# Third attention as one stream of groups of four heads, with its exponential in two instructions and its masks ahead of the scores

**Profile.** How to read it: one execution, slowest core, us unless ns; L and a number is a source line. 1 busy time by engine, 2 the same in 40 slices (tenths; PEclk the granted TensorE clock), 3 DMA queues, 4 the chain that set the end, 5 groups by cost and what they waited for, 6 DMA issues and landing times.

```text
span 1083.2 us, 39645 instructions
## 1 busy us (share of the span) xinstructions
PE 855.8 (79%) x16359; PEld 544.3 (50%) x16359; DVE 674.9 (62%) x2314; ACT 494.8 (46%) x1987; POOL 391.7 (36%) x473
## 2 busy tenths in 40 slices
PE   3778777788989786969688796967766899999717
PEld 3444443344545464546455464645444567667506
DVE  5644544756434576676667676666766567667573
ACT  2423333456531465656565465655555435435201
POOL 0476550454316294674829285670020000000000
PEclk9999999959899898999999899999999899999768
DMA  8000000400000000000000000000200000000101
GB/s 258 6 1 1 2 1 1 145 2 2 1 20 8 6 6 11 4 14 4 14 4 13 4 4 13 5 14 4 51 34 4 2 1 0 0 0 0 40 0 39
DMA packets 32519, 20.00 MB, mean 18 GB/s; under 512 B 23136, under 2 KB 29280, under 8 KB 32352
## 3 DMA queue, kind: packets, MB, share of 16 engines
q1 hardware_dynamic: 27168, 17.04, 5.6%
q10 hardware_dynamic: 5184, 0.59, 0.4%
HBM read 14.47 MB, written 1.05 MB: 14 GB/s over the span
## 4 chain that ended last, share of the span: by engine, by line
PE 59%; DVE 23%; ACT 7%; issue 6%; POOL 0%; DMA 0%; ACTq 0%; DVEq 0%; POOLq 0%
PE banks L1378 15%; PE banks L1325 5%; PE banks L322 4%; DVE work L1661 4%; DVE gate_r L1657 4%; DVE h_ring L1675 3%; PE banks L1348 3%; ACT nzh L1507 3%; DVE pre_n L1666 3%; PE banks L1690 3%; PE banks L307 3%; PE banks L336 2%; PE banks L551 2%; PE banks L523 2%; PE banks L975 2%
## 5 line engine op out<-in xcount | busy, mean ns | idle before, releaser
L1378 PE MATMUL banks<-w_qkv,h_ring 128*4 128x64 f32 x12288 | 228.1, 223 | 111.0 <-DVE h_ring L1675 98.2
L1378 PEld LDWEIGHTS banks<-w_qkv,h_ring 128*4 128x4 f32 x12288 | 178.5, 89 | 214.4 <-DVE h_ring L1675 197.2
L1498 ACT ACTIVATE banks<-gate_r 128x8 f32<-128x8 f32 x256 | 46.2, 180 | 182.0 <-DVE gate_r L1657 182.0
L307 PE MATMUL banks<-zero 128*128 128x512 bf16 x360 | 113.0, 395 | 2.0 <-PE banks L461 2.0
L1657 DVE STREAM_TRANSPOSE gate_r<-banks 128x64 f32<-128x64 f32 x256 | 64.0, 250 | 79.3 <-PE banks L1378 75.5
L1661 DVE STREAM_TRANSPOSE work<-banks 128x64 f32<-128x64 f32 x256 | 76.6, 299 | 2.9 <-PE banks L1378 2.6
L1675 DVE TENSOR_TENSOR_SCAN h_ring<-banks,nzh 128x24 f32<-128x24 f32 x256 | 52.9, 207 | 32.4 <-ACT nzh L1507 0.8
L1666 DVE TENSOR_TENSOR_SCAN pre_n<-banks,work 128x16 f32<-128x16 f32 x256 | 48.7, 190 | 26.9 <-DVE work L1661 0.9
L1668 DVE STREAM_TRANSPOSE banks<-gate_z 128x64 f32<-128x64 f32 x256 | 60.4, 236 | 6.0 <-ACT gate_z L1503 4.8
L1532 POOL TENSOR_TENSOR work<-work 128x512 f32<-128x512 f32 x14 | 17.8, 1271 | 125.1 <-ACT work L1435 125.1
L1503 ACT ACTIVATE gate_z<-banks 128x64 f32<-128x64 f32 x256 | 57.1, 223 | 11.0 <-PE banks L1378 10.6
(11 more groups left out here) (394 smaller groups left out, 1820.2 us busy)
## 6 DMA issues: line engine op xcount, KB each, us to landing
big<-in_x SPq DMA_DIRECT2D x1, 1024.0 KB, 5.8
w_gate<-in_L_ffn_w_gate SPq DMA_DIRECT2D x1, 1024.0 KB, 5.0
shared<-in_L_ffn_w_down SPq DMA_DIRECT2D x1, 1024.0 KB, 7.6
w_gate<-in_L_ffn_W SPq DMA_DIRECT2D x1, 1024.0 KB, 7.0
shared<-in_L_ffn_W SPq DMA_DIRECT2D x1, 1024.0 KB, 6.6
out_x<-big SPq DMA_DIRECT2D x4, 256.0 KB, 2.2
w_qkv<-in_L_cond_W_qkv SPq DMA_DIRECT2D x1, 768.0 KB, 7.0
w_qkv<-in_L_attn_W_qkv SPq DMA_DIRECT2D x1, 768.0 KB, 8.7
```

What stands on the lines that cost most here:

```text
L307: nc.tensor.matmul(bank[:, :], zero16[:, 0:P], zero16[:, :], start=True, stop=True, skip_group_check=True)
L1378: mm = nc.tensor.matmul(bank[32 * j:32 * j + B, 0:64], h_col(t, c), w_hh[:, c, g, :].rearrange("p (m n) -> p m n", m=KC)[:, :, 32 * j:32 * ...
```

**Timings so far.**

| | us |
|---|---|
| median of 3 runs (1087.1 to 1097.12) | 1093.78 |
| profiled execution | 1084.97 |
| its span, first to last instruction | 1083.2 |
| PE busy in the span | 855.8 (79%) |
| DVE busy | 674.9 (62%) |
| ACT busy | 494.8 (46%) |
| POOL busy | 391.7 (36%) |

**Computes.**

```
q, k, v = split(x @ w_qkv)              # 16 heads of 16
q, k = rotary(q), rotary(k)             # x1*c - x2*s, x2*c + x1*s
scores = q @ k.T / sqrt(16)             # (4, 16, 256, 256)
scores = where(tril, scores, -inf)
out = softmax(scores) @ v
x = x + out.reshape(b, t, 256) @ w_o
```

**Patch.** The four loops become one unrolled stream of 16 groups, in the form of the first attention, made causal.

- **Groups on row quarters.** `kz` goes; the keys lie in `c_kT`, one buffer for four heads. Tile 0 of the queries has its scores in columns 0 to 127 of a bank and tile 1 in columns 128 to 383 (`AT`).
- **Masks ahead.** Before the scores of a group, eight bf16 matmuls open the columns of the diagonal with -1e30; the scores add to them. Those of banks 0 and 1 wait for the first exponential of the group before, those of banks 2 and 3 for the second. `by_key` does the same with operands swapped, ahead of its wait for the copied queries.
- **Largest** in two instructions, tile 1 first; `rows_again` transposes tile 1 after the first and tile 0 after the second. The exponential has no bias and is two instructions of two banks, 768 columns each.
- **The batch's ends move into the stream.** q and k of the next batch after group 0's `by_key` and in group 1; v in group 2; its head transposes in group 3 and in group 0 of the next; the output's transposes, normalising and projection of the batch before in groups 1 to 3. Nothing is projected for a fifth batch.
- **Engines.** The rotation of batches 1 to 3 is POOL's (`rope`, from `raw`, which ACT copies out of PSUM); batch 0's stays on DVE. `hist` moves to `probs_b` and is read by the matmuls in place, so `aT` goes. `w_2` is loaded after `e_dn`, a wait inside the GRU's stage.

```diff
+        AT = (slice(0, P), slice(P, 3 * P))
+        def rope(op, b, t, x, done):
...
+            op.tensor_tensor(z[:, :, :, 0:HD // 2], x[:, :, :, HD // 2:HD], table(HD, HD + HD // 2), ALU.mult)
+            op.tensor_tensor(z[:, :, :, HD // 2:HD], x[:, :, :, 0:HD // 2], table(HD + HD // 2, 2 * HD), ALU.mult)
+            done(op.tensor_tensor(y, x, table(0, HD), ALU.mult))
+            return op.tensor_tensor(c_qkp[b % 2][:, t, :, 0:HD], turned[:, 0, :].rearrange("p (h e) -> p h e", e=HD),
+                                    turned[:, 1, :].rearrange("p (h e) -> p h e", e=HD), ALU.add).then_inc(c_rot, 1)
...
+            def scores(G):
...
+                for n in range(2):
+                    if G:
+                        pe.wait_ge(c_e, 2 * G - 1 + n)
+                    for j in (2 * n, 2 * n + 1):
+                        for t in range(ST):
+                            nc.tensor.matmul(bank[j][:, AT[t].stop - P:AT[t].stop], ident16[:, :], later16[:, :], start=(t == 0), stop=False, skip_group_check=True)
+                for t in range(ST):
+                    for j in range(4):
+                        r = slice(32 * j, 32 * j + 32)
+                        mm = nc.tensor.matmul(bank[j][:, AT[t]], c_qT[b % 2][r, g, t * P:(t + 1) * P], c_kT[b % 2][r, g, 0:P * (t + 1)],
+                                              start=False, stop=True, skip_group_check=True)
+                mm.then_inc(c_s, 1)
...
+                for n, t in enumerate((1, 0)):
+                    pe.wait_ge(c_m, 2 * G + n + 1)
+                    mm = nc.tensor.transpose(pR[:, t * P:(t + 1) * P], c_qkp[b % 2][:, t, 4 * g:4 * g + 4, :].rearrange("p h e -> p (h e)"), ident)
+                mm.then_inc(c_r, 1)
...
+            def by_key(G):
+                b, g = divmod(G, 4)
+                for t in range(ST):
+                    for j in range(4):
+                        nc.tensor.matmul(bank[j][:, AT[t].stop - P:AT[t].stop], later16[:, :], ident16[:, :], start=(t == 0), stop=False, skip_group_check=True)
+                pe.wait_ge(c_re, G + 1)
+                for t in range(ST):
+                    for k in range(t + 1):
+                        for j in range(4):
+                            r = slice(32 * j, 32 * j + 32)
+                            o = AT[t].start + k * P
+                            mm = nc.tensor.matmul(bank[j][:, o:o + P], c_kT[b % 2][r, g, k * P:(k + 1) * P], c_qR[G % 2][r, t * P:(t + 1) * P],
+                                                  start=False, stop=True, skip_group_check=True)
+                mm.then_inc(c_k, 1)
...
-            with pe.Fori(0, B) as i:
-                keep_warm(6, pT[0])
-                pe.wait_ge(rd_act, i + 14)
-                pe.wait_ge(rd_dve, i + 14)
-                head_rows(pe, i)
-                pe.wait_ge(s_vcp, i + 1)
-                attn_pe(pe, i, ahead=lambda t: project(i + 2, t))
-                out_proj(pe, i, w_out3)
-                end_round(pe, s_proj, i + 1, rd_pe)
...
+            v_in(0)
+            keep_warm(10, bank[0])
+            pe.wait_ge(c_vc, 1)
+            for t in range(ST):
+                pe.wait_ge(c_rot, t + 1)
...
+                else:
+                    head_tile(pR, 0, 0, 1, 0)
+                    head_tile(pO, 0, 1, 1, 0)
+                    keep_warm(6, bank[0])
+            keep_warm(3, bank[0])
+            for G in range(4 * B):
+                b, g = divmod(G, 4)
+                scores(G)
+                if g == 0 and b:
+                    heads_in(b, 0, 1)
+                    heads_in(b, 1, 1)
+                if g == 1 and b + 1 < B:
+                    qk_in(b + 1, 1)
+                if g == 2 and b:
+                    out_rows(b - 1, 1)
+                if g == 3 and b + 1 < B:
+                    heads_in(b + 1, 0, 0)
+                    heads_in(b + 1, 1, 0)
+                if G:
+                    values(G - 1)
+                rows_again(G)
+                by_key(G)
+                if g == 0 and b + 1 < B:
+                    qk_in(b + 1, 0)
+                if g == 1 and b:
+                    out_rows(b - 1, 0)
+                if g == 2 and b + 1 < B:
+                    v_in(b + 1)
+                if g == 2 and b:
+                    out_cols(b - 1)
+                if g == 3 and b:
+                    projected(b - 1)
...
+                for j in (slice(0, 2), slice(2, 4)):
+                    nc.scalar.activation(c_p[G % 2][:, j, :], quad_c[:, j, 0:3 * P], ACT.Exp).then_inc(c_e, 1)
...
+                for t in (1, 0):
+                    nc.vector.tensor_reduce(c_qkp[b % 2][:, t, 4 * g:4 * g + 4, HD], quad_c[:, :, AT[t]], AX.X, ALU.max, negate=True).then_inc(c_m, 1)
...
-            next_round(sp, 18)
+            sp.wait_ge(e_dn, 2 * TILES)
```

More of the change, by code:

```diff
@@ L1689, in project, with head_tile @@
                     for k in range(KC):
-                        mm = nc.tensor.matmul(o, aT[:, k, t * P:(t + 1) * P], w_qkv3[:, k, w0:w1],
+                        mm = nc.tensor.matmul((pY if b else pO)[:, t * D:(t + 1) * D], tokens(b, t, k), w_qkv3[:, k, 2 * D:3 * D],
                                               start=(k == 0), stop=(k == KC - 1), skip_group_check=True)
-                mm.then_inc(s_qkv3, 1)
+                mm.then_inc(c_qkv, 1)
+            def head_tile(out, b, side, half, t):
+                for c in range(2):
+                    h0 = side * NH + 4 * (2 * half + c)
+                    mm = nc.tensor.transpose(out[:, c * S + t * P:c * S + (t + 1) * P], c_qkp[b % 2][:, t, h0:h0 + 4, :].rearrange("p h e -> p (h e)"), ident)
+                return mm
@@ new lines, in values @@
+            def values(G):
+                b, g = divmod(G, 4)
+                pe.wait_ge(c_e, 2 * G + 2)
+                if g == 0:
+                    pe.wait_ge(c_vc, b + 1)
+                if g % 2 == 0 and G:
+                    pe.wait_ge(c_oqc, G // 2)
+                if G == 0:
+                    pe.wait_ge(c_tc, 2)
+                for k in range(ST):
+                    for j in range(4):
+                        o = (g % 2) * S
+                        mm = nc.tensor.matmul(pO[32 * j:32 * j + 32, o + k * P:o + S], c_vs[b % 2][:, k, 4 * g + j, :],
+                                              c_p[G % 2][:, j, k * S:S + k * P], start=(k == 0), stop=(k == ST - 1), skip_group_check=True)
+                mm.then_inc(c_v, 1)
@@ new lines, in out_rows @@
+            def out_rows(b, t):
+                pe.wait_ge(c_oqc, 2 * b + 2)
+                if b + 2 < B:
+                    pe.wait_ge(c_qc, 2 * b + 3 + t)
+                elif b + 1 < B:
+                    pe.wait_ge(c_tc, 4 * b + 5 + t)
+                else:
+                    pe.wait_ge(c_x, b)
+                for g in range(4):
+                    mm = nc.tensor.transpose((pX, pY)[t][:, g * P:(g + 1) * P], oq[:, g, t * P:(t + 1) * P], ident)
+                mm.then_inc(c_ot, 1)
@@ new lines, in v_out, with heads_out @@
+            def v_out(b):
+                act.wait_ge(c_qkv, 3 * b + 3)
+                if b >= 2:
+                    act.wait_ge(c_v, 4 * b - 4)
+                nc.scalar.copy(c_vs[b % 2][:, :, :, 0:HD], (pY if b else pO)[:, :].rearrange("p (t h e) -> p t h e", t=ST, e=HD)).then_inc(c_vc, 1)
+            def heads_out(b, side, half, src):
+                act.wait_ge(c_t, 4 * b + 2 * half + side + 1)
+                if b >= 2 and half == 0:
+                    act.wait_ge(c_k, 4 * b - 4)
+                nc.scalar.copy((c_qT, c_kT)[side][b % 2][:, 2 * half:2 * half + 2, :].rearrange("p g s -> p (g s)"), src[:, :]).then_inc(c_tc, 1)
@@ new lines, in block_sums @@
+            def block_sums(b):
+                v.wait_ge(c_x, b + 1)
+                chain.done(nc.vector.tensor_reduce(brT[:, :, b * NBLK:(b + 1) * NBLK], xT[:, :, b * S:(b + 1) * S].rearrange("p c (n s) -> p c n s", n=NBLK), AX.X, ALU.add))
+            next_round(v, 14)
+            for t in range(ST):
+                v.wait_ge(c_qkv, t + 1)
+                if t:
+                    v.wait_ge(c_rot, t)
+                rope(nc.vector, 0, t, (pX, pY)[t][:, :], chain.done)
+            for half in range(2):
+                v.wait_ge(c_t, 2 * half + 1)
+                nc.vector.tensor_copy(c_qT[0][:, 2 * half:2 * half + 2, :].rearrange("p g s -> p (g s)"), (pX, pR)[half][:, :]).then_inc(c_td, 1)
@@ new lines, in phase5_dve @@
+            for G in range(4 * B):
+                b, g = divmod(G, 4)
+                top(G)
+                rows_out(G)
+                if g == 0 and b >= 2:
+                    block_sums(b - 2)
+                if g == 2 and b:
+                    out_normalised(b - 1, 1)
+                if g == 1 and b:
+                    out_normalised(b - 1, 0)
+                if g == 3 and b:
+                    projected_out(b - 1)
+            block_sums(B - 2)
+            for t in range(ST):
+                out_normalised(B - 1, t)
@@ L1775, in phase6_pe @@
+            projected_out(B - 1)
```

(3 more changed lines are left out.)

390 lines of the change are left out of this document (185 added, 205 removed).

**Outcome.** Faster: a run takes 2.6% less time than it did.

The changed kernel takes 1062.18 us in the median of 4 runs (1061.37 to 1065.38), the one before 1091.18 in the same comparison (4 runs, 1087.10 to 1097.12): a ratio of 0.9736, 95% interval 0.9681 to 0.979. That is 29.0 us less where 22.3 were forecast. The profiled execution took 1065.38 us with a span of 1063.6, against 1084.97 and 1083.2.

The account below looks back on a forecast made before the run. The third attention was taken as PE-bound with serial batch ends; 15.6 + 1.6 + 102.8 + 11.0 + 3.9 + 10.35 = 145.2 us against 167.5, so 1093.78 - 22.3 = 1071.5 us, range 1056 to 1085.

Parts of the forecast that it names:

- Head 15.6: Third attention's start, from the last history copy to the first mask: 15.6 us, ended by zero matmuls and transposes.
- First masks and scores 1.6: First group's masks, set-up change and scores on PE: 0.45 + 0.15 + 1.0 = 1.6 us.
- The ring 6.85: Serial chain of one four-head group, masks through scores, largest, transpose, copy, scores by key, exponential: 6.85 us, 15 times.
- dearer small matmuls: Rival: scores by key cost by instructions, +0.6 us per group, 9.6 in all, giving 1081; chance 0.16.
- Overflows 11.0: Batches' extras exceeding PE's gaps, 1.87 us under the largest (first) and 1.78 after scores by key (second): 11.0 us together.
- The changes of set-up: Switching PE's array between whole, row and column quarters: 0.15 us each, three counted per group.
- other three changes: Part of the small-matmul rival: three uncounted set-up changes per group at 0.15, 7 us in all, giving 1079.
- Last group 3.9: Stream's last group, from its scores to its scores by key: 3.9 us.
- Tail 10.35: Third attention's end: last exponential 1.55, values 0.8, copy 0.6, eight transposes 0.9, then 6.5 to the next stage.
- The clock: Rival: PE's idle gaps lower the granted clock; slower than before from 28% of the stream on; chance 0.05.
- POOL: Rotation of batches 1 to 3, 3.5 us per tile, costed at nothing; rival that it comes late, chance 0.03.
- The 1.8 us around the span: Whole execution: time outside the profiled span, 1084.97 against 1083.2 us, left unchanged.

Follow-up runs that it names:

- e10: The changed kernel with PE waiting for both largest and both exponentials before the batches' extras, so none are hidden: 1095.89 us, ratio 1.0067 to the kernel before.
- e8: The kernel before with its third attention's four passes written out and nothing projected for a fifth batch: 1083.77 us, ratio 0.9962.
- after_again: The changed kernel run once more, unedited: 1060.54 us against 1089.12 for the kernel before, ratio 0.9722.
- e2: The changed kernel with the exponential as one instruction of four banks instead of two: 1064.29 us, ratio 0.9772 to the kernel before.
- e3: The changed kernel with all masks behind the scores and the scores by key instead of ahead: 1072.48 us, ratio 0.9841 to the kernel before.

**Why the prediction was right, and where its sizes were off.**

Forecast 1071.5 us, measured 1062.18: inside the range of 1056 to 1085 and faster, as forecast, with the likeliest case 9.3 too slow. Against its own time the stage was to be 145.2 and is 135.9. Term by term, with these rows of the chain of after, from the head and the tail:

```profile
859.80 5.18 PE banks L1558 x8
864.98 1.73 PE banks L1568 x8
...
870.60 1.31 PE banks L1575 x12
...
983.24 1.92 PE banks L1685 x8
...
985.22 0.59 PE banks L309 x2
```

- **Head 15.6, measured 13.96** (858.60 to 872.56). The eight records of q and k ended at 864.98, 6.4 us in, where I had them 8.0 in: the granted clock was low for 3.4 us here and for 6.8 before. I had copied the ramp of the earlier trace rows as if it were fixed. After them the order and the zero matmuls ended last, as said.
- **First masks and scores 1.6, measured 1.36.**
- **The ring 6.85, measured 6.65.** Scores 0.91 for 1.0, by key 0.99 for 1.15, masks with set-up 0.40 for 0.37, largest 1.83 for 1.84, transpose 0.34, copy 0.44, exponential 1.52 as forecast. The quarters run nearly by their columns: 12 matmuls of 128 columns took 0.95 to 0.99, where 0.75 x 1.19 = 0.9 is the time by columns and 1.8 that by instructions, so the rival "dearer small matmuls" fell. Fifteen times 0.2 is 3 us.
- **Overflows 11.0, measured 5.9: the step that was most off.** In the first gap I charged 0.75 behind the values, two set-up changes and both transposes; the chain has 0.38 (911.57), so group 1 is over by 0.8 and not 1.2, and the head transposes by nothing. In the second I took the room as 1.78; from the end of the scores by key to the end of the four masks it is 971.99 - 970.00 = 1.99, so group 2 is over by 0.8 and not 1.0, and q and k or the projection by 0.33 and not 0.6.
- **The changes of set-up** were right in size, and one of the two was charged twice. v takes 1.73 us behind other matmuls of the whole array (864.98) and 1.92 behind row quarters (920.04); head transposes take 1.31 / 12 = 0.11 each, so 0.87 for eight, and 1.02 behind row quarters (923.72); two transposes take 0.38 behind column quarters (911.57) and 0.23 behind the whole array in e10. So a change back to the whole array costs 0.15 to 0.19, inside the time of what stands behind it, and for that reason the chain shows no gap. The 1.91 for q and k in the earlier trace rows was taken behind row quarters and held such a change already, and the 0.45 for two transposes in the earlier trace rows was taken behind a wait; those two make up the 0.37. The 0.48 of group 3 (925.53) is no dearer change: there the second transpose waits for the largest. The rival's "other three changes" added nothing to the sum: what stands behind them took 0.91 (scores), 0.99 (by key) and 0.79 (values), no more than the rows it was scaled from gave. The Trainium skill ("TensorEngine Tiling (Array Packing)", Key Properties) has every change of mode drain TensorE; the trace agrees, with 0.15 to 0.19 for the changes above.
- **Last group 3.9, measured 3.70.**
- **Tail 10.35, measured 11.26.** This went the other way. The projection of batch 2 (1.92) and three zero matmuls (0.65) stand ahead of the last values, which start at 985.81, and outlast the exponentials they hide under (983.24 + 1.6) by 1.0. I had counted that projection as overflow between groups, where no group follows.
- **The clock** stayed at 1.00 in the stream in both profiles of the changed kernel. In seven of the nine profiles of its edits it fell there, for up to 15 us of a stream of 139.1 (e10) and at a price of 0.6 to 5.8 us, never for the 28% that the rival needed. That both profiles of the changed kernel are without a fall may thus be partly luck: the rival was cheap here, and not absent.
- **POOL** took 3.8 us a tile for 3.5, from 880.40 to 888.06 for both, and its heads are wanted in group 3, from 894.38: in time.
- **The 1.8 us around the span and the other stages** I had left alone. The last stage was 2.3 shorter in this pair of profiles, but e8, which is the kernel before in all but one stage, has it at 68.9 as well. That is spread of the executions, and no gain.

The profiled execution would have given 1062.7 by my sum and took 1065.4, so against its own time the saving came out 2.7 us too large, though the stage saved 9.3 more: 14.3 us more in what stands ahead of the stage, where the work is the same, hid it. The medians (29.0, and 28.6 in after_again) and the stage (31.6, of which 1.6 is the shorter low clock in its head) agree to 1 or 2 us. That the median came out 9.3 under the forecast has a second part: the sum started from 1093.78, and the kernel before had 1091.18 in this comparison.

**What gave the gain.** A group of four heads takes 6.65 us in the ring where it took 5.4 in the loop, so the ring is slower for the heads. But PE works only some 4.4 of the 6.65 (it is busy 5.04 us from 965.28 to 971.99, and 0.66 of that are transposes of the output), and the rest of the time takes the batches' extras, 34.2 us of them, all but the 5.9 in the stream and 1.0 in the tail. Before, PE was busy 158.8 of 168 us, with no room to hide anything. Of the 31.6 us, 4 are the projection for a fifth batch (e8) and 1.6 the low clock in the head.

**What to carry to other kernels.**

A serial ring that is slower than the loop it replaces can still win, if its idle gaps are where the rest of the stage's work can go: count the extras, lay them into the gaps one by one, and pay only for what sticks out. Put openers (masks, zero fills) ahead of the operation that is waited for, and split an instruction that frees several banks, so that the next engine starts on the first ones: here up to 0.8 us a group for both together, 0.28 of it for the split. Read a change of this size from its own stretch and from medians, since one pair of profiles had 14 us from another loop in it.

**What the runs showed of the hardware.**

- A change of the array from row or column quarters back to the whole array cost 0.15 to 0.19 us here, inside the time of the first instructions behind it: v 1.92 us behind row quarters and 1.73 behind the whole array, eight transposes 1.02 and 0.87, two transposes 0.38 behind column quarters and 0.23 behind the whole array. The other way the starts of the records show it: the first matmul on row quarters starts 0.15 us after the start of the last mask, where masks follow each other by 0.06, as a fp32 transpose of the whole array followed a mask in the kernel before.
- Four masks took 0.40 us behind a wait and eight 0.61 (e2), but eight took 0.45 right behind other matmuls of the whole array and 0.57 behind row quarters (e3): a mask is 0.06, and the rest is the start.
- The same loop of rounds, with the same instructions, took 484.5 to 499.3 us over thirteen profiles, longest where the granted clock was 0.50 for the longest time (67 us against 18 to 30). The places of the falls changed from execution to execution of one kernel.
